# Attention products grouped by query tile and by even and odd key tiles, in matmuls of 128 columns

### What does this kernel compute?

```python
def reference(x, adj, L0_gnn_x2, L0_gnn_v, L1_gnn_W):
    # layer 0: x1 = x, x2, v of 2048 x 256
    q = x1.reshape(n, 8, 32).transpose(1, 0, 2) * 32 ** -0.5
    k = x2.reshape(n, 8, 32).transpose(1, 0, 2)
    vv = v.reshape(n, 8, 32).transpose(1, 0, 2)
    scores = jnp.einsum('hnd,hmd->hnm', q, k)
    scores = jnp.where(adj > 0, scores, -9e15)
    attn = jax.nn.softmax(scores, axis=-1)
    out = jnp.einsum('hnm,hmd->hnd', attn, vv)      # the products that are changed
    x = _layernorm(x + out.transpose(1, 0, 2).reshape(n, -1))
    # layer 1: Wh = x @ W.T, softmax over masked cosine similarities of Wh, times Wh
    x = _layernorm(x + _L1_gnn_ref(x, adj, L1_gnn_W))
    return x
```

### What does the change do?

The two query tiles of a step go to different groups of 32 output partitions, and the key tiles are split into even and odd instead of mod 4. Each product of 256 columns becomes two of 128 columns with the same weights, so there are twice as many matmuls and weight loads, over the same number of columns. `o_ps` then holds two partial sums for 128 columns per step; the output of two steps is 256 wide instead of 512, so its copy is half as wide, two turns are left of four, and VectorE's sum adds two parts instead of four.

```diff
-            o_part = sb0("o_part", [P, 2 * QB])
+            o_part = sb0("o_part", [P, 2 * P])
...
-                for i in range(2 * QT):
+                for i in range(2):
                     mm = pe.transpose(score_ps[:, slot, i * P:(i + 1) * P], o_part[:, i * P:(i + 1) * P], ident[:])
...
-                for q in range(4):
-                    j = 4 * g + q
-                    mm = pe.matmul(o_ps[HD * q:HD * q + HD, s % 2, :], raw[b][2][:, j, :], pt[:, j, :],
-                                   start=(g == 0 and s % 2 == 0), stop=(g == PVG - 1), skip_group_check=True)
+                for j in range(4 * g, 4 * g + 4):
+                    for i in range(QT):
+                        row = HD * (QT * (j % 2) + i)
+                        mm = pe.matmul(o_ps[row:row + HD, 0, (s % 2) * P:(s % 2 + 1) * P], raw[b][2][:, j, :],
+                                       pt[:, j, i * P:(i + 1) * P], start=(j < 2 and s % 2 == 0), stop=(j >= NT - 2),
+                                       skip_group_check=True)
                 mm.then_inc(pv_done, 1)
...
-                nc.scalar.copy(o_part[:], o_ps[:].rearrange("p a b -> p (a b)")).then_inc(o_taken, 1)
+                nc.scalar.copy(o_part[:], o_ps[:, 0, :]).then_inc(o_taken, 1)
...
-                nc.vector.tensor_reduce(total, score_ps[:, slot, 0:512].rearrange("p (i g d) -> p i d g", g=4, d=HD),
+                nc.vector.tensor_reduce(score_ps[:, slot, 512:512 + 2 * QT * HD].rearrange("p (s a) -> p s a", s=2),
+                                        score_ps[:, slot, 0:2 * P].rearrange("p (s h a) -> p s a h", s=2, h=2),
                                         mybir.AxisListType.X, ALU.add).then_inc(folded, 1)
```

### What does the profiler show before the change?

The page is one execution under the profiler, slowest core; times in us unless marked ns, Lnnn a source line. Parts: engine busy times, 40 slices in busy tenths (PEclk is TensorE's granted clock), DMA queues, the critical chain, the costliest instruction groups (busy, mean ns, idle before and its releaser), DMA issues. The chain is left out here.

```text
span 725.8 us, 16294 instructions
## 1 busy us (share of the span) xinstructions
PE 703.2 (97%) x6160; PEld 565.5 (78%) x6160; DVE 604.4 (83%) x1080; ACT 575.7 (79%) x904; POOL 179.1 (25%) x204
## 2 busy tenths in 40 slices
PE   6899999999999999999999999999998999999995
PEld 6677777777778777877777777777766899999994
DVE  4897898888889889888888898899949768869775
ACT  4999999989999999999999999999969753625302
POOL 6899961100200110020011011111350222222231
PEclk8999999999999999999999999999999999999997
DMA  9954328600271253027025103666600000000001
GB/s 306 226 179 174 117 94 185 89 16 2 59 204 17 59 154 65 1 64 202 14 59 167 24 1 69 107 144 140 127 1 1 1 2 1 1 30 2 29 2 58
DMA packets 89836, 57.93 MB, mean 80 GB/s; under 512 B 78240, under 2 KB 82592, under 8 KB 87712
## 3 DMA queue, kind: packets, MB, share of 16 engines
q1 hardware_dynamic: 87696, 56.37, 31.3%
q10 hardware_dynamic: 2064, 0.52, 0.4%
HBM read 25.43 MB, written 10.49 MB: 49 GB/s over the span
## 5 line engine op out<-in xcount | busy, mean ns | idle before, releaser
L749 PE MATMUL turn_ps<-ident,prob 128*128 128x128 f32 x2048 | 259.8, 272 | 0.0
L1005 ACT ACTIVATE prob<-prob,neg_max 128x2048 f32<-128x2048 f32 x128 | 259.0, 2028 | 0.2 <-DVE neg_max L1225 0.2
L749 PEld LDWEIGHTS turn_ps<-ident,prob 128*128 128x128 f32 x2048 | 236.1, 141 | 25.8 <-issue 0.4
L1013 ACT COPY pt<-turn_ps 128x512 f32<-128x512 f32 x390 | 210.7, 603 | 37.5 <-PE turn_ps L749 36.8
L1225 DVE CUSTOM_DVE_ANT_0 prob<-score_ps,mask,neg_max 128x1024 f32<-128x1024 f32 x128 | 164.3, 1284 | 34.6 <-PE score_ps L729 20.6
L729 PE MATMUL score_ps<-k_hl,q_hl 128*128 128x512 f32 x512 | 184.8, 442 | 3.6 <-DVE neg_max L1225 3.5
L1225 DVE CUSTOM_DVE_ANT_0 prob<-score_ps,mask 128x1024 f32<-128x1024 f32 x128 | 155.9, 1218 | 7.6 <-PE score_ps L729 7.3
L819 PE MATMUL o_ps<-pt,raw_v 128*32 128x256 f32 x2048 | 125.0, 382 | 0.6 <-DVE pt L1255 0.6
L729 PEld LDWEIGHTS score_ps<-k_hl,q_hl 128*128 128x128 f32 x512 | 77.2, 190 | 36.7 <-DVE neg_max L1225 25.8
L819 PEld LDWEIGHTS o_ps<-pt,raw_v 128*32 128x32 f32 x2048 | 59.2, 109 | 59.1 <-issue 25.0
L1255 DVE COPY pt<-turn_ps 128x512 f32<-128x512 f32 x122 | 79.7, 684 | 10.9 <-PE turn_ps L749 9.6
(11 more groups left out here) (149 smaller groups left out, 590.2 us busy)
## 6 DMA issues: line engine op xcount, KB each, us to landing
adj_in<-in_adj SPq DMA_DIRECT2D x11, 1024.0 KB, 5.1
mask_kept<-mask SPq DMA_DIRECT2D x16, 512.0 KB, 4.7
q_hl<-stage SPq DMA_DIRECT2D x24, 256.0 KB, 3.9
attn<-in_adj SPq DMA_DIRECT2D x5, 1024.0 KB, 7.1
k_hl<-stage SPq DMA_DIRECT2D x12, 256.0 KB, 4.5
k_hl<-stage SPq DMA_DIRECT2D x24, 128.0 KB, 3.7
x_raw<-in_x SPq DMA_DIRECT2D x1, 2048.0 KB, 8.5
raw_q<-in_x SPq DMA_DIRECT2D x6, 256.0 KB, 7.1
```

Source lines behind the costliest of these rows:

```text
L749: mm = pe.transpose(turn_ps[bank_of(s, u)][:, j * P:(j + 1) * P], prob[:, (s % 2) * QT + i, (g * TG + j) * P:(g * TG + j + 1) * P], ident[:])
L1005: nc.scalar.activation(prob[:, slot, :], prob[:, slot, :], ACT.Exp, bias=neg_max[:, r, 1:2], scale=-1.0, accum_out=row_sum[:, r:r + 1]).th ...
L1013: nc.scalar.copy(pt[:, g * TG:(g + 1) * TG, i * P:(i + 1) * P], turn_ps[bank_of(s, u)][:].rearrange("p (a b) -> p a b", a=TG)).then_inc(ac ...
```

### How long did it take before?

| | |
|---|---|
| time, median of 3 runs (lowest, highest) | 728.1 us (727.84, 728.12) |
| the profiled execution: time, span | 727.55 us, 725.8 us |
| TensorE products and turns (PE) busy | 703.2 us, 97% of the span |
| TensorE weight loads (PEld) busy | 565.5 us, 78% |
| VectorE (DVE) busy | 604.4 us, 83% |
| ScalarE (ACT) busy | 575.7 us, 79% |
| GpSimd (POOL) busy | 179.1 us, 25% |
| granted clock of TensorE, mean | 0.989 of full speed |

### Faster or slower?

About level: a run takes 0.22% more time than it did.

The changed kernel takes 729.52 us (median of 19 runs, 728.82 to 731.17) against 727.93 us before, measured beside it (19 runs, 727.35 to 729.32). The ratio is 1.0022, with a 95% interval of 1.0015 to 1.0029: 1.6 us more. The profiled execution took 728.82 us, its span is 727.1 us (725.8 before).

A forecast was written before the change was run, and what follows sets the result against it. The prediction took TensorE to set the pace in layer 0; -7.0 us for removed output turns plus 1 to 4 us for the products gave -6 to -3 us, likeliest 724 us, range 718 to 740 us.

The forecast's parts named there:

- the first one: In layer 0 TensorE sets the pace, so its added or removed work moves the time nearly one to one, in 64 steps.
- the saving of 7.0 us: Output turns on TensorE: two of four removed per pair of steps, 0.22 us in each of 32 pairs, 7.0 us in all.
- The price of the products: TensorE's products as 64 records of 128 columns: 0.01 to 0.07 us more a step, 1 to 4 us in 64 steps.
- The strongest way to a slower kernel: Load and product pairs hit a 43 ns floor: products take 3.0 us a step, 1.05 us more; time about 788 us.
- the small term that stood in the forecast's own sum: The added time of TensorE's products in 128-column records, 1 to 4 us in 64 steps.

### Why was the prediction wrong?

**The main cause.** The change takes two turns off TensorE in each pair of steps, and those turns did not lie on the path. In a step with an output turn, the scores behind it wait for VectorE's fourth mask pass, which reads the `score_ps` slot that they need; the turns run beside that pass. Already before the change the pass ended last, by 0.09 us a step: with it cut short, such a step took 7.85 us in place of 7.94. With the turns, the copy and the sum made smaller and the products left as they were, the kernel took 727.43 us against 727.51 us before (ratio 0.9999, 0.9990 to 1.0008). When the mask pass was cut by about 0.5 us in these steps, the changed kernel took 720.71 us and the kernel before 725.25 us: with VectorE no longer last, removing the same two turns shortens such a step by 0.19 us. What is left is the cost of the products: with them alone changed, the kernel took 729.55 us, 2.0 us above the kernel before beside it (ratio 1.0026, 1.0016 to 1.0036), where the whole change took 729.52 us and cost 1.6 us (1.0022, 1.0015 to 1.0029).

**The step that failed** is the first one: "what the change adds to TensorE or takes from it in a step should move the time nearly one to one". It was argued from an average over 300 us: ScalarE waited for TensorE's turns, and TensorE's matmuls left no idle time. Both are true, and neither says what TensorE itself waits for at that place. Its records overlap: a 128-column record lasts 273 ns while the next starts 109 ns later, so a wait of up to about 0.16 us between matmuls leaves no gap in TensorE's busy time. Even after the change, with a wait that the loads' row shows as 0.27 us, TensorE reads 99.7% to 99.8% busy between 200 and 400 us, where it read 100% before. The rows show it for the stretch from 200 to 300 us, in the kernel before and then after (length of the stretch, then busy us and records of TensorE's matmuls, its loads, VectorE, ScalarE and GpSimd; granted clock, DMA share, GB/s):

```profile
200.00:300.00 100.00, 100.00 (x963) 77.74 (x956) 88.50 (x152) 92.40 (x133) 4.40 (x8) 1.00 0.37 90
...
200.00:300.00 100.00, 99.76 (x1366) 85.46 (x1366) 86.77 (x150) 91.05 (x134) 5.54 (x10) 1.00 0.38 91
```

One timeline of a step with an output turn, with VectorE's rows in it, would have shown it: in the kernel before the mask pass ended 0.07 us ahead of the next scores' load and enclosed all the output turns (298.00 to 299.28 us, the turns 298.49 to 299.09). The timeline that the forecast was read from, 300 to 308 us, held the products and turns of a step without an output turn, and the saving of 7.0 us was priced from it. The Trainium skill, "Perfetto Trace Analysis", section "Identifying the Most-Contended Engine", warns that the busy share of matmuls is a poor measure of how close a kernel is to its roofline, because matmuls are pipelined. By that rule TensorE's 100% before the change was no proof that it had nothing to wait for, and the trace agrees with the 0.27 us wait at 99.7% busy. That 729.5 us lies inside the stated 718 to 740 us does not speak for the mechanism: the forecast was 724 us, and the time moved the other way.

**What was right.** The price of the products was forecast as 0.01 to 0.07 us a step, from rounds of four records at 111 to 115 ns. Measured: a round of about 0.11 us, the products 1.95 to 1.96 us long against 1.93, and 0.024 us a step between the 15th and the 58th start of products, which is 1.5 us in 64 steps, about the 1.6 us measured. The Trainium skill, "TensorE: Matmul & The Clock Gate", section "Wait — 56ns, not 53.3ns?", gives a fixed cost of about 2.5 ns for each matmul beyond its columns. An estimate by that page: each quarter of the array runs 16 records a step instead of 8, so 8 x 2.5 = 20 ns, close to the 24 ns of the trace. The starts of the records in one step agree: from the second round on, rounds start 215.9 ns apart before and 109.2 ns after, so two short rounds take 2.5 ns more than a long one.

**The strongest way to a slower kernel**, a floor of 43 ns for each pair of load and product that would have led to 788 us, did not occur: pairs run at 28 ns, and in the changed kernel the 64 loads of a step start (1.69 - 0.11) / 63 = 25 ns apart. In the kernel before, the loads start in groups of four, one group for each round of the products, so the 43 ns were the pace of the 256-column products and not a limit of the loads. The kernel did end slower, but by the small term that stood in the forecast's own sum, once the saving beside it was gone.

**What did give back time** was small: in the last head VectorE has one operation more on each output, so there the output's own slot came free last, and a smaller output path made three steps shorter by 0.64 us in all. With the smaller path alone (products as before) the same three steps gained as much, and with the products alone they gained nothing.

### What carries over to other kernels?

Work taken off a busy engine is worth its time only where that engine's next instruction was waiting for it and for nothing else. So lay the timeline of the very step that holds the work beside the other engines' rows, and see what releases the next instruction after it, above all where two buffers are handed round: the pass that still reads the other buffer may end last, and close behind. To find out what a saving is worth apart from such a wait, shorten the wait in both kernels and compare them: here the change costs 1.6 us with the wait and brings 4.5 us without it.

### What did the runs show of the hardware?

Four products with 128x32 weights in different quarters of the array start almost together and then go in rounds. The round halves with the columns (0.22 us for 256, 0.11 us for 128), although the number of loads and products doubles; the loads, of 110 ns each, run beside the products of earlier rounds. Twice as many instructions for the same columns cost 0.024 us in 1.95 us, little more than 1%.

The step from the 14th to the 15th start of products took 8.63 us in the changed kernel, 8.35 in the kernel with the changed products alone and 8.65 in the changed kernel with the fourth mask pass cut short, against 7.93 before, and 7.94 and 7.85 in the two kernels with the old products. In the three kernels with the new products, and in none of the others, scores waited once for a transfer of `k_hl` there: 0.43 us in the changed kernel, 0.16 us with the products alone and 0.76 us with the short mask pass. For the changed kernel, the first rows show who waited for `k_hl` and `q_hl` transfers over the whole span; the second, the traffic of instructions between 139 and 140 us (queue, kind: packets, MB, share of the DMA engines); the third, the two smaller `k_hl` transfers issued between 134 and 144 us, in the kernel before and then after (size, us to landing):

```profile
who waited for it (us, times):
  PE score_ps L729: 0.4, 1
```

```profile
q8 instruction: 1, 0.02, 6.2%
```

```profile
k_hl<-stage SPq DMA_DIRECT2D x2, 128.0 KB, 4.1
...
k_hl<-stage SPq DMA_DIRECT2D x2, 128.0 KB, 5.1
```

These two had a median of 5.1 us to landing in the changed kernel and with the short mask pass and 4.8 us with the products alone, against 4.1 us in the three others. The three kernels with twice as many products fetch more instructions through the DMA engines (66 packets on that queue against 50 in the three others), and one packet falls into this busy stretch in all three, in none of the others. That this packet delayed the transfer fits the six profiles, but no run isolated it. It is a single event in each of three profiles, and it made the step longer by 0.4 us with the products alone, 0.7 us in the changed kernel and 1.0 us with the short mask pass. In the changed kernel it and the 0.64 us given back in the last head nearly cancel, so the sum of the terms, 1.5 + 0.7 - 0.64 us, stays at the 1.6 us measured.
